# Gated attention with a mixture of experts: how routing probabilities pass through DRAM, and where batch 1's x_lo stands

## The diff under test

The store of the probabilities is one transfer of 128 x 32 values in place of four of 32 x 32. The scratch tensor keeps the order of the partitions, (P, P // 4), so that a load reads each expert's 512 probabilities as four runs of 128, and a load of n experts as four runs of 128 n. `spread_b` is laid out in the same way, and ScalarE's copy puts the values in order while it reads. Batch 0's first copies to PSUM go from steps 6, 7, 8 and 9 to 5, 6, 7 and 8; that of step 5 stands behind the weight roundings of its step. `hidden_step(1)` goes from step 7 to step 6. `x2_low` of batch 1 goes ahead of `hidden_step` in step 13.

```diff
+FIRST_BROUGHT = 5
 def hid_done(s):
...
-        return {6: 1, 7: 3, 8: 5}[s]
+        return {6: 2, 7: 3, 8: 5}[s]
...
 def bring_step(g):
-    late = {0: 6, 1: 7, 2: 8, 3: 9, 8: 20, 9: 22, 10: 23, 11: 24, 12: 25, 13: 26, 14: 28, 15: 30}
+    late = {0: 5, 1: 6, 2: 7, 3: 8, 8: 20, 9: 22, 10: 23, 11: 24, 12: 25, 13: 26, 14: 28, 15: 30}
...
-        spread_b = sb("spread_b", [P, E, TOK])
+        spread_b = sb("spread_b", [P, 4, E * P])
...
             def store_probs(b, place, landed):
                 sp.wait_ge(s_pp, b + 1)
-                for q in range(4):
-                    sp.dma_start(place.rearrange("e (i q t) -> q (e i) t", i=T, q=4)[q],
-                                 prob_t[q * P // 4:(q + 1) * P // 4, b]).then_inc(landed, 16)
-                sp.wait_ge(landed, 16 * 4)
+                sp.dma_start(place, prob_t[:, b]).then_inc(landed, 16)
+                sp.wait_ge(landed, 16)
+
+            def load_probs(first, n, place):
+                rows = place.rearrange("(q r) t -> q (r t)", q=4)[:, first * P:(first + n) * P]
+                return sp.dma_start(spread_b[:, :, first * P:(first + n) * P], rows.unsqueeze(0).broadcast_to([P, 4, n * P]))
...
-                sp.dma_start(spread_b[:, e:e + n],
-                             scratch_0[e:e + n].unsqueeze(0).broadcast_to([P, n, TOK])).then_inc(s_spread_0[q], 16)
+                load_probs(e, n, scratch_0).then_inc(s_spread_0[q], 16)
...
-                sp.dma_start(spread_b[:, 2 * q:2 * q + 2],
-                             scratch[2 * q:2 * q + 2].unsqueeze(0).broadcast_to([P, 2, TOK])).then_inc(s_spread[q], 16)
+                load_probs(2 * q, 2, scratch).then_inc(s_spread[q], 16)
...
-                act.activation(PB[g % 2][:], spread_b[:, e], ACT.Copy).then_inc(s_pb1, 1)
+                spread = spread_b[:, :, e * P:(e + 1) * P].rearrange("p q (i t) -> p i q t", i=T)
+                act.activation(PB[g % 2][:].rearrange("p (i q t) -> p i q t", i=T, q=4), spread, ACT.Copy).then_inc(s_pb1, 1)
...
             for s in range(STEPS):
                 silu_step(s)
-                for g in range(HALVES):
-                    if bring_step(g) == s:
-                        bring(g)
+                if s != FIRST_BROUGHT:
+                    brings(s)
...
                 for h in range(high_weights_done(s - 1), high_weights_done(s)):
                     w_high(h)
+                if s == FIRST_BROUGHT:
+                    brings(s)
...
+                if s == 13:
+                    x2_low(1, 2, slice(0, TOK))
                 for j in range(hid_done(s - 1) if s else 0, hid_done(s) if s < 28 else 0):
                     hidden_step(j)
...
-                if s == 13:
-                    x2_low(1, 2, slice(0, TOK))
...
-    scratch = nc.dram_tensor("scratch", (E, TOK), F32, kind="Internal").ap()
-    scratch_0 = nc.dram_tensor("scratch_0", (E, TOK), F32, kind="Internal").ap()
+    scratch = nc.dram_tensor("scratch", (P, P // 4), F32, kind="Internal").ap()
+    scratch_0 = nc.dram_tensor("scratch_0", (P, P // 4), F32, kind="Internal").ap()
```

More of the change, by code:

```diff
@@ L449, in hidden_high, with brings @@
                 act.activation(hid_hi[:, s % RING], hid[:, s % SHORT], ACT.Copy).then_inc(s_hhi, 1)
-            for s in range(STEPS):
-                silu_step(s)
+            def brings(s):
                 for g in range(HALVES):
@@ L455, in _ @@
                         bring(g)
+            for s in range(STEPS):
+                silu_step(s)
+                if s != FIRST_BROUGHT:
+                    brings(s)
                 if s == 0:
```

## What the kernel has to compute

```python
x = x + tanh(g_xattn[0]) * attention(layernorm(x), ctx)      # 2 x 512 tokens, D = 128, 77 context rows
t = layernorm(x)
scores = einsum('btd,ed->bte', t, gate_w)                    # E = 8 experts
topk_scores, topk_idx = top_k(scores, 2)
topk_probs = softmax(topk_scores)
total_probs = sum(one_hot(topk_idx, E) * topk_probs[..., None], axis=-2)
h12 = einsum('btd,ehd->bteh', t, w12)                        # H = 256 per half
hidden = silu(h12[..., :H]) * h12[..., H:]
expert_out = einsum('bteh,edh->bted', hidden, w3)
y = sum(total_probs[..., None] * expert_out, axis=-2)
x = x + tanh(g_ffn[0]) * y
```

## Where the time went without the edit

| what | us |
| --- | --- |
| median of 3 runs (lowest, highest) | 93.21 (93.06, 94.0) |
| the profiled execution's own time | 93.59 |
| its span | 91.8 |
| PE busy | 86.8 (95%) |
| PEld, the weight loads, busy | 70.1 (76%) |
| DVE busy | 63.8 (70%) |
| ACT busy | 63.4 (69%) |
| POOL busy | 64.8 (71%) |

### Profiler output for the unedited kernel

One profiled execution on the slowest core, in us unless ns is written; L12 is line 12 of the kernel. 1 busy time (PEld: TensorE's weight loads), 2 busy tenths in 40 slices (PEclk: granted clock), 3 DMA queues, 4 the chain that ended last, 5 costly groups with the idle time before them and its releaser, 6 DMA issues.

```text
span 91.8 us, 1499 instructions
## 1 busy us (share of the span) xinstructions
PE 86.8 (95%) x429; PEld 70.1 (76%) x429; DVE 63.8 (70%) x180; ACT 63.4 (69%) x134; POOL 64.8 (71%) x75
## 2 busy tenths in 40 slices
PE   5999999799999999999899999999999999999960
PEld 4597999688776767687788888888888888888940
DVE  0378799889997997565666956569667998664040
ACT  2465477899799999887446743598996959742210
POOL 6058655999967899999992681089996698995000
PEclk9999999999999999999999999999999999999998
DMA  1968991000199400000000004990000030000012
GB/s 24 323 192 313 420 423 38 0 0 5 33 296 386 203 0 0 0 0 7 0 0 4 0 7 161 375 368 14 0 0 7 0 114 4 0 0 0 0 42 72
DMA packets 3416, 8.80 MB, mean 96 GB/s; under 512 B 720, under 2 KB 1360, under 8 KB 3280
## 3 DMA queue, kind: packets, MB, share of 16 engines
q1 hardware_dynamic: 3120, 8.49, 25.7%
q10 hardware_dynamic: 288, 0.22, 0.8%
HBM read 8.15 MB, written 0.56 MB: 95 GB/s over the span
## 4 chain that ended last, share of the span: by engine, by line
PE 62%; POOL 14%; DMA 9%; ACT 7%; DVE 2%; issue 2%; SPq 1%; DVEq 0%; ACTq 0%
POOL hid_lo L308 8%; PE H1a L768 7%; PE H2a L768 7%; PE H2b L768 7%; PE H1b L768 7%; POOL w_lo L302 5%; DMA par_a<-params_a 4%; PE Yb L797 4%; DMA spread_b<-scratch 4%; PE Yb L799 4%; PE Yb L801 4%; PE Ya L797 3%; PE Ya L799 3%; PE Ya L801 3%; DMA scratch<-prob_t 2%
## 5 line engine op out<-in xcount | busy, mean ns | idle before, releaser
L308 POOL TENSOR_TENSOR hid_lo<-hid,hid_hi 128x512 fp32r<-128x512 f32 x31 | 39.5, 1298 | 10.4 <-ACT hid_hi L449 10.3
L449 ACT ACTIVATE hid_hi<-hid 128x512 fp32r<-128x512 f32 x32 | 19.2, 622 | 1.4 <-DVE hid L605 1.4
L302 POOL TENSOR_TENSOR w_lo<-w_raw,w_hi 128x384 fp32r<-128x384 f32 x16 | 16.1, 1016 | 2.1 <-DVE x_n L552 1.0
L598 DVE TENSOR_TENSOR glu<-silu,H2a 128x512 f32<-128x512 f32 x16 | 10.9, 683 | 7.7 <-ACT silu L443 5.1
L598 DVE TENSOR_TENSOR glu<-silu,H2b 128x512 f32<-128x512 f32 x15 | 10.2, 682 | 4.0 <-ACT silu L443 3.3
L605 DVE TENSOR_TENSOR hid<-glu,PBa 128x512 f32<-128x512 f32 x16 | 10.9, 682 | 2.8 <-POOL hid_lo L308 1.8
L443 ACT ACTIVATE silu<-H1b 128x512 f32<-128x512 f32 x15 | 8.9, 592 | 5.3 <-PE H1b L768 5.1
L443 ACT ACTIVATE silu<-H1a 128x512 f32<-128x512 f32 x16 | 9.5, 591 | 3.3 <-PE H1a L768 3.2
L605 DVE TENSOR_TENSOR hid<-glu,PBb 128x512 f32<-128x512 f32 x16 | 10.6, 682 | 0.1
L768 PE MATMUL H1a<-x_hi,w_hi 128*128 128x512 f32 (+1 forms) x17 | 7.0, 411 | 0.5 <-ACT x_hi L384 0.5
L290 POOL TENSOR_TENSOR rstd<-var_eps,minus_half 128x4 f32<-128x4 f32 (+1 forms) x4 | 3.5, 871 | 5.3 <-DVE var_eps L515 5.2
(11 more groups left out here) (218 smaller groups left out, 209.5 us busy)
## 6 DMA issues: line engine op xcount, KB each, us to landing
spread_b<-scratch SPq DMA_DIRECT2D x5, 512.0 KB, 5.1
w_raw<-weights SPq DMA_DIRECT2D x3, 768.0 KB, 6.2
spread_b<-scratch SPq DMA_DIRECT2D x1, 1024.0 KB, 7.0
w_raw<-weights SPq DMA_DIRECT2D x2, 384.0 KB, 4.0
x_in<-x SPq DMA_DIRECT2D x2, 256.0 KB, 3.6
spread_b<-scratch SPq DMA_DIRECT2D x2, 256.0 KB, 3.6
out<-x_n SPq DMA_DIRECT2D x1, 256.0 KB, 2.0
out<-x_n SPq DMA_DIRECT2D x2, 128.0 KB, 1.7
```

The lines of the kernel that those rows point to most:

```text
L302: pool.tensor_tensor(out=w_lo[:, h], in0=w_raw[:, h], in1=w_hi[:, h], op=ALU.subtract).then_inc(s_wlo, 1)
L308: pool.tensor_tensor(out=hid_lo[:, s % RING], in0=hid[:, s % SHORT], in1=hid_hi[:, s % RING], op=ALU.subtract).then_inc(s_hlo, 1)
L449: act.activation(hid_hi[:, s % RING], hid[:, s % SHORT], ACT.Copy).then_inc(s_hhi, 1)
L598: dve.tensor_tensor(glu[:, s % RING], silu[:, s % SHORT], H2[bank_of(s)][:], ALU.mult).then_inc(s_glu, 1)
```

## A guess before measuring

TensorE was taken to set the pace around the change, with GpSimd's chain pacing the middle of batch 0. Gains of 0.44 us (`x_lo` first) and 0.2 us (`hid_lo` waits) made 0.64 us: 92.6 us, range 92.0 to 93.5.

## On the chip

The edit cost 4.1% of the run time.

| | median us | lowest, highest | ratio to before, 95% interval |
| --- | --- | --- | --- |
| before | 93.38 | 93.06, 94.0 | |
| changed | 97.31 | 97.13, 97.5 | 1.0413 (1.035 to 1.0475) |

Each row is four runs; the time before given ahead of the change was of three of these four. The change makes the kernel slower by 4.1%, 3.9 us. The profiled execution took 97.17 us with a span of 95.4, 3.6 us over the span before. TensorE's clock was granted in full in both (0.997 and 1.0), and the busy times are the same as before to within 0.3 us, so the extra time is waiting.

What follows compares the result with a forecast made beforehand.

Steps and rivals of the forecast that it cites:

- The step that failed: Batch 0's first load of the probabilities: still takes 3.27 us, so lands at about 25.8 instead of 27.04.
- its way to slower: 512-byte runs double the first load's 3.27 us, the copy holds ScalarE and TensorE some 2 us: about 95 us; chance 0.11.
- their move: Batch 0's copy to `PBa` follows its step's two `w_hi`, near 26.3 in place of 27.07.
- GpSimd's chain: Middle of batch 0: begins some 0.7 us earlier; weight loads' four `hid_lo` waits, 1.3 us, give back about 0.2.
- the three issues saved: Batch 0's single store saves three issues of about 0.42 us, 1.26 us, so the first load lands earlier.
- `x_lo` first: Before batch 1's gate scores: `x_lo` runs from about 42.4 to 43.1, ahead of TensorE; 0.44 us reach the end.
- The strided copy: ScalarE's copy to PSUM: its strided read should cost what the straight one did.

## Looking back

### Why the prediction was wrong

The prediction was 92.6 us, within 92.0 to 93.5; 97.3 were measured, 4.1% over before.

**The main cause: loads in runs of a quarter land late.** The step that failed said that the first load of the probabilities would still land in 3.27 us. It took 5.2. With the experts' probabilities lying as four runs instead of one, a load of one expert moves 512 bytes at a time and one of two experts 1,024. The trace has 6,393 packets instead of 3,416 for the same 8.80 MB, and the loads of 512 KB took 9.4 us instead of 5.1. In the changed kernel, with the loads alone put back to one run per expert, the time came down from 97.3 us to 94.0 (ratio to before 1.0072, from 1.0413). In the kernel before, with the loads alone in quarter runs, it went up from 93.5 to 97.4 (1.0418). The prediction had this as its way to slower, at about 95 us, with a chance of 0.11 for all that is slower by over 1%. There it put the first load at twice its 3.27 us, too much, and counted only that load, too little: the second and third copies waited too (1.72 and 0.43 us), and TensorE's three waits for `glu` came to 3.4 us, the last 0.3 of them behind the fourth copy.

**A second cause: the copies to PSUM, one step ahead, stand in front of `silu`.** The prediction took their move as free as long as the data is there. With the loads in one run per expert and everything else the same, the moved copies, and the `hid` and `hid_hi` that moved with them, cost 1.5% (1.0072 against 0.9923), and with the late loads 2.9% (1.0413 against 1.0126), as a wait in front of `silu` reaches TensorE. Two parts of it were seen. The fourth copy needs a PSUM bank that is free only after the fourth `hid`, which VectorE computes in that same step behind `glu`, and ScalarE waited 1.41 us for it; with that copy alone put back a step, the kernel with one run per expert went from 1.0072 to 1.0025, a step that the traces bear out and the intervals do not resolve. The rest, 1.0%, lies with the first three copies and the second `hid_hi`, which the change put ahead of step 8's `silu`, from step 8 into step 7. Both take ScalarE's time ahead of a `silu`; with that fourth copy put back TensorE still waited 0.4 us for a `glu`. How the 1.0% splits between them is open.

**GpSimd's chain did not begin earlier.** The prediction had it start 0.7 us sooner and counted 0.2 us for it. In the changed kernel its first `hid_lo` began at 33.82, against 30.13 before. With the loads in one run per expert and the copies moved it began at 30.07, though its copy came at 25.72 instead of 27.07; and as that execution had issued its store 0.50 us earlier, the `hid_lo` came 9.56 us after the store's issue, against 9.12 before: later, and not earlier. The first `hid_hi` in between has its own place in ScalarE's order, in step 7 behind `silu` and a copy, and the change did not move it. Data that is ready earlier gives nothing when the next reader's place in the program stays.

**The store was sized right.** 1.26 us were forecast for the three issues saved; from issue to landing it went from 2.76 to 1.43 us, 1.33 less. It brought little, as before the change the first copy, at 27.07, stood directly behind the `silu` that began at 26.45, and had hardly waited for its load. The kernel with one store, loads in one run per expert, the copies in their old steps and `x_lo` first took 0.9923 of before, and `x_lo` first alone 0.9947; the intervals overlap, so the store's own gain is not resolved. From that kernel the ratios add up to the measured one: 0.8% better, 2.0% for the quarter runs, 1.5% for the moved copies, and 1.4% more as the two came together, 4.1% over before.

**`x_lo` first was right.** 0.44 us were forecast; alone it gave 0.5 us (ratio 0.9947, 0.9917 to 0.9978), and TensorE's wait ahead of the gate scores was gone.

**The strided copy was right.** It took 0.60 us, as the straight one had.

### What to carry to other kernels

When a layout is changed to make one small transfer cheaper, count the runs of the large transfers that read it: here a store of 16 KB landed 1.3 us sooner, and each load took 1.9 to 4.5 us longer to land. Before moving an instruction ahead in the order of an in-order engine, ask what it then stands in front of and whether its reader moves too; a place that is harmless while the data is early becomes a stall of the path that sets the pace when it is late. Where a change has several parts, time them alone: `x_lo` first and the single store, with the loads in one run per expert and the copies in their old steps, were 0.8% better than the kernel before, hidden in a change that was 4.1% worse.

### What the runs showed of the hardware that was not expected

In the changed kernel the packets themselves were not what took the time. In the trace's transfer records, the first half of the packets of the two one-expert loads were 128 of 2,048 bytes before, which started within 1.45 us and took 153 ns each on average, and 512 of 512 bytes after, which started within 3.25 us and took 41 ns each. Over 16 engines that is 1.2 us of packet time before and 1.3 after, and yet they were spread over more than twice the time. The engines were idle between short packets; between 24 and 26 us their busy share was 0.35 to 0.42. The busy share of the queue that carries these loads and most other transfers hardly rose over the whole span, from 25.7% of 91.8 us to 27.7% of 95.4. The pace went by the number of packets: all 2,048 of batch 0's loads, of 512, 1,024 and 2,048 bytes, started over 11.5 us and the 2,048 of batch 1's, all of 1,024 bytes, over 10.6, 179 and 193 per us, where the kernel before started 512 larger ones in 6.7 and 6.5 us for the same bytes. That something hands out packets at about this rate fits, and is not shown. One trace is less clean: with quarter runs and the copies in their old steps, the first load's packets took 91 ns each on average, the engines were busy over 0.9 of the time from 24 to 27 us, and the load landed in 5.9 us.

The Trainium skill, in "DMA: Bandwidth & Descriptors", section "Specifications", puts the smallest transfer for full rate at 512 bytes. By that the quarter runs should have been no slower. Here the first 256 KB took 5.2 us in runs of 512 bytes against 3.27 in runs of 2,048, and 512 KB took 9.4 in runs of 1,024 against 5.1 in runs of 4,096. The measurement decides. Its section "Why small descriptors are slow (HBM only)" names a fixed overhead of about 3 cycles per packet beside one cycle for each 32 bytes; an estimate from that page is 76 cycles for 2,048 bytes in four runs against 67 in one, 13% more. In the changed kernel's trace the packets' own time rose by 7% (1.22 to 1.31 us), and the time to landing of the whole first load by 59% (3.27 to 5.2 us), so such an overhead is not what made it late.

A single store into scratch ordered by expert landed 2.04 us after its issue, and the single store into scratch in the order of the partitions 1.43. Both move the same 16 KB in pieces of 128 bytes. Issuing the first took the Sync engine's queue 0.65 us and the second 0.33, and their first packets started 1.26 and 0.83 us after the start of the issue, so most of the difference lies ahead of the first packet. The reason is open.

The store, whose own gain could not be resolved with early loads, seems to be worth more when the loads are late. The kernel with quarter runs alone and the one with quarter runs, one store and `x_lo` first (both with the copies in their old steps) differ by 2.9% of the time before, 2.9 us between the medians (97.40 and 94.51), while the store came 1.3 us earlier and `x_lo` is worth 0.5. The traces show where TensorE waits longer with four stores: 1.85 against 1.25 us for a `glu` and 0.83 against 0.17 for a `hid_lo` in batch 0, and 0.58 against nothing in batch 1, whose first load is late too; 1.8 us in all. The rest, about 1 us between the medians, is hardly more than their intervals (1.0344 to 1.0491 and 1.0082 to 1.017) leave room for, and stays open.
